# Extra matmuls of a batch moved two steps apart in a softmax attention

**Profiler page.** One profiled execution on the slowest core, in us unless ns is written; L12 is line 12 of the kernel. 1 busy time (PEld: TensorE's weight loads), 2 busy tenths in 40 slices (PEclk: granted clock), 3 DMA queues, 4 the chain that ended last, 5 costly groups with the idle time before them and its releaser, 6 DMA issues. The chain is left out here.

```text
span 1048.5 us, 18528 instructions
## 1 busy us (share of the span) xinstructions
PE 925.5 (88%) x6760; PEld 484.4 (46%) x6760; DVE 704.7 (67%) x1074; ACT 626.6 (60%) x1354; POOL 342.2 (33%) x329
## 2 busy tenths in 40 slices
PE   3947999999999999997998986798668999999997
PEld 2712344434444444436888985532123444344443
DVE  5575989897989899912333358557756677676653
ACT  2205767776878788773332322375457787877875
POOL 3110000133624420002666600255542466454300
PEclk9556979987999999998999999699779999999999
DMA  5393303040513230005777561129895999999700
GB/s 181 141 341 113 144 2 142 3 165 20 184 48 139 83 104 3 4 8 176 209 223 209 173 188 61 40 60 134 132 117 61 100 106 103 105 113 105 88 11 21
DMA packets 80607, 114.32 MB, mean 109 GB/s; under 512 B 12834, under 2 KB 57892, under 8 KB 77828
## 3 DMA queue, kind: packets, MB, share of 16 engines
q1 hardware_dynamic: 74228, 95.27, 45.0%
q0 software_dynamic: 6288, 17.86, 4.9%
HBM read 56.00 MB, written 33.57 MB: 85 GB/s over the span
## 5 line engine op out<-in xcount | busy, mean ns | idle before, releaser
L763 DVE TENSOR_REDUCE a_nmax<-quad 128x2 f32<-128x1024 f32 x256 | 303.0, 1221 | 50.1 <-PE quad L463 47.6
L643 ACT ACTIVATE a_probs<-bank 128x512 f32<-128x512 f32 x339 | 190.9, 598 | 61.8 <-PE bank L480 42.3
L1654 ACT ACTIVATE a_late<-quad 128x256 f32<-128x256 f32 (+3 forms) x512 | 180.3, 460 | 46.4 <-PE quad L1443 41.1
L492 PE MATMUL av<-a_probs,a_va 128*32 128x256 f32 x2048 | 174.3, 415 | 0.9 <-ACT a_probs L643 0.6
L1792 DVE SCALAR_TENSOR_TENSOR a_late<-a_late,const 128x512 f32<-128x512 f32 x128 | 117.1, 923 | 75.0 <-ACT a_late L1654 74.6
L463 PE MATMUL quad<-k_stack,q_stack 24*128 24x512 f32 x512 | 139.0, 541 | 12.1 <-DVE a_nmax L763 10.2
L480 PE MATMUL bank<-q_stack,k_stack 26*128 26x512 f32 x339 | 142.2, 526 | 0.2 <-DMA q_stack<-a_nparts 0.2
L643 ACT ACTIVATE a_probs<-misc 128x512 f32<-128x512 f32 x173 | 103.3, 597 | 56.0 <-PE bank L480 48.0
L1078 POOL DMA_INDIRECT expert_rows<-m_ob,m_xr x78 | 74.6, 957 | 155.0 <-DVE m_ob L1177 126.8
L1443 PE MATMUL quad<-q_stack,k_stack 96*128 96x256 bf16 (+3 forms) x512 | 104.1, 304 | 7.6 <-ACT a_late L1654 3.8
L1454 PE MATMUL av<-a_late,a_va 128*32 128x512 f32 (+3 forms) x1024 | 98.4, 457 | 9.7 <-DVE a_late L1792 9.2
(11 more groups left out here) (255 smaller groups left out, 1398.6 us busy)
## 6 DMA issues: line engine op xcount, KB each, us to landing
m_wu<-packed_weights SPq DMA_DIRECT2D x39, 384.0 KB, 3.5
spread<-a_parts SPq DMA_DIRECT2D x48, 256.0 KB
q_stack<-a_parts SPq DMA_DIRECT2D x96, 128.0 KB, 7.6
k_stack<-a_parts SPq DMA_DIRECT2D x96, 128.0 KB, 8.0
q_stack<-spread SPq DMA_DIRECT2D x8, 1024.0 KB, 5.9
k_stack<-spread SPq DMA_DIRECT2D x8, 1024.0 KB, 9.9
sorted_rows<-in_shape_constants POOLq DMA_DIRECT2D x1, 5200.0 KB, 24.9
m_xr<-sorted_rows SPq DMA_DIRECT2D x39, 130.0 KB, 2.9
```

The costliest lines, as they stand in the source:

```text
L492: last = pe.matmul(av[STRIP * j:STRIP * (j + 1), at], va[b % 2][:, kt, GH * j + c, :], probs[:, (GH * s + j) % 8, at], start=(kt == 0 and ...
L643: act.activation(probs[:, (GH * s + j) % 8, :], col_bank(n)[:, :], ACT.Exp, scale=scale).then_inc(col_free, 1)
L763: dve.tensor_reduce(nmax[quad % 2][:, at:at + 2 * TT:TT], row_slot(n)[:, :, :], AX_X, ALU.max, negate=True)\
L1654: act.activation(probs[:, (64 * b + n) % 12, kt * P:T], quad[:, n % 4, kt * P:T], ACT.Square, bias=1.0, scale=0.25)\
```

**Old kernel.**

| what | before |
|---|---|
| time, median of 3 runs (us) | 1049.62 (1040.97 to 1053.23) |
| the profiled execution: its time, its span (us) | 1050.34, 1048.5 |
| mean granted TensorE clock, share of full speed | 0.913 |
| busy over the span: PE, DVE, ACT, POOL (us) | 925.5, 704.7, 626.6, 342.2 |
| first and last read of the attention's sums, `read_o` (us) | 112.4, 468.7 |

**Task.**

```python
xn = _layernorm(x, axis=-1)                       # x: (8, 512, 128)
q, k, v = (split_heads(_binlinear(xn, W, b)) for W, b in ...)
att = jnp.einsum('bhtd,bhsd->bhts', q, k) * Dh ** (-0.5)
att = jax.nn.softmax(att, axis=-1)
y = jnp.einsum('bhts,bhsd->bhtd', att, v)
s = _binlinear(merge_heads(y), Wp, bp)
...
x = x + s * silu(mixture_of_experts(xn))          # then the second layer
```

**Change tried.** The extras of a batch move to other steps: `gather` from 1 and 2 to 1 and 3, `turn_y` from 4 to 5, `project` from 6 to 7, `q_k` from 3 and 5 to 9 and 11, `values` from 9 to 13. The routing's count moves from step 21 to step 22. The sync queue issues `spread` after the third `max_rows` of a batch rather than after the first, and `stack` after the fourth rather than after the second; ahead of the first batch the order stays as it was. The readers on ScalarE and VectorE move with the matmuls.

```diff
-        COUNT_AT = 21
+        GATHER_AT, TURN_AT, PROJECT_AT, QK_AT, VALUES_AT, COUNT_AT = (1, 3), 5, 7, (9, 11), 13, 22
...
@@ sync queue
                     if 0 <= NG * b + 2 + c < QUADS:
                         max_rows(NG * b + 2 + c)
-                    if c == 0 and b + 2 < B:
+                    if c == (2 if b >= 0 else 0) and b + 2 < B:
                         spread(b + 2, 0)
                         spread(b + 2, 1)
-                    if c == 1 and b + 2 < B:
+                    if c == (3 if b >= 0 else 1) and b + 2 < B:
                         stack(b + 2)
...
@@ TensorE
-                if t in (1, 2) and b >= 1:
-                    gather(b - 1, t - 1)
-                if t == 4 and b >= 1:
+                if t in GATHER_AT and b >= 1:
+                    gather(b - 1, GATHER_AT.index(t))
+                if t == TURN_AT and b >= 1:
                     turn_y(b - 1)
-                if t in (3, 5) and b + 2 < B:
-                    q_k(b + 2, t // 2 - 1)
-                if t == 6 and b >= 1:
+                if t in QK_AT and b + 2 < B:
+                    q_k(b + 2, QK_AT.index(t))
+                if t == PROJECT_AT and b >= 1:
                     project(b - 1)
                 if s == COUNT_AT:
                     count()
-                if t == 9 and b + 1 < B:
+                if t == VALUES_AT and b + 1 < B:
                     values(b + 1)
```

More of the change, by code:

```diff
@@ L231, in attention0 @@
                 units.append(("max", s + AHEAD, 1))
-            if s >= 16 and s % 16 in (1, 2):
-                units.append(("gather", s // 16 - 1, s % 16 - 1))
-            if s >= 16 and s % 16 == 6:
+            if s >= 16 and s % 16 in GATHER_AT:
+                units.append(("gather", s // 16 - 1, GATHER_AT.index(s % 16)))
+            if s >= 16 and s % 16 == PROJECT_AT:
                 units.append(("proj", s // 16 - 1, 0))
@@ L246, in attention0 @@
             cols += [("s", s, j) for j in range(GH)]
-            if t == 4 and b >= 1:
+            if t == TURN_AT and b >= 1:
                 cols.append(("y", b - 1, 0))
-            if t in (3, 5) and b + 2 < B:
-                cols.append(("qk", b + 2, t // 2 - 1))
-            if t == 9 and b + 1 < B:
+            if t in QK_AT and b + 2 < B:
+                cols.append(("qk", b + 2, QK_AT.index(t)))
+            if t == VALUES_AT and b + 1 < B:
                 cols.append(("v", b + 1, 0))
@@ L704, in _ @@
                     read_o(b, 0)
-                if t == 4 and b >= 1:
+                if t == TURN_AT and b >= 1:
                     read_y(b - 1)
-                if t in (3, 5) and b + 2 < B:
-                    read_qk(b + 2, t // 2 - 1)
-                if t == 9 and b + 1 < B:
+                if t in QK_AT and b + 2 < B:
+                    read_qk(b + 2, QK_AT.index(t))
+                if t == VALUES_AT and b + 1 < B:
                     read_v(b + 1)
@@ L958, in _ @@
                     maxima(s + AHEAD, 1)
-                if t in (1, 2) and b >= 1:
-                    divide(b - 1, t - 1)
-                if t == 6 and b >= 1:
+                if t in GATHER_AT and b >= 1:
+                    divide(b - 1, GATHER_AT.index(t))
+                if t == PROJECT_AT and b >= 1:
                     read_s(b - 1)
```

**After the run.** About level: a run takes 0.39% more time than it did.

| what | before | after |
|---|---|---|
| time, median of 42 runs each (us) | 1043.11 (1036.82 to 1053.23) | 1047.45 (1042.94 to 1052.56) |
| ratio after to before, 95% interval | | 1.0039 (1.0025 to 1.0053) |
| profiled execution: its time, its span (us) | 1050.34, 1048.5 | 1041.95, 1040.2 |
| mean granted TensorE clock | 0.913 | 0.923 |
| first and last `read_o` (us) | 112.4, 468.7 | 116.0, 466.1 |

The change costs 0.39%, which is 4.1 us of 1043.1 (2.6 to 5.5 us). The two profiled executions stand the other way round: the one of before is among its longest, the one of after among its shortest. They are used here stage by stage, not by their spans.

What follows compares the result with a forecast made beforehand. VectorE was taken to set the pace in plain steps. Extras saving 0.5 to 1.0 us a batch, less about 0.3, over seven batches gave net 1.5 to 5 us; some 3.5 off 1049.6 gave 1046 us, range 1037 to 1054.

Steps and rivals of the forecast that it cites:

- a gain that was to outweigh them: Attention batches: moved extras save 0.5 to 1.0 us in a batch, as TensorE regains lead in plain steps.
- the turned rows: Attention: leaving the step with the turned maxima, where two waits overlapped, gives back about 0.3 us a batch.
- VectorE sets the pace in plain steps: First layer's attention: two reductions take 2.29 us a step; TensorE is ahead by at most one unit, so extras delay VectorE.
- five extras which now stand after a plain step: Each batch of the attention: each such extra was to save 0.1 to 0.2 us of VectorE idle.
- the stacks would still be in: Sync queue: transfers eight steps later still land about 10 us ahead of the row scores reading them; no new wait.
- the sum: Seven attention batches: savings of the extras less the turned rows' cost, a net gain of 1.5 to 5 us.
- a gain of 3.5 us: Whole kernel: the net gain taken off 1049.6 us, said to be less than the spread of times before.

**Why the prediction was wrong, and what it had right.**

Two costs of about equal size make up the 4.1 us, and a gain that was to outweigh them didn't come.

The first cost lies in the first batch, and it is TensorE's clock; the prediction had no term for it. The attention begins at half clock (1.2 GHz). A plain step has scores and value weights whose matmuls use a strip of the array each, and at half clock TensorE was 100% busy with them for 30 us without the clock rising. The first batch has no gather or output yet, so its first long matmuls over the full array are the projections for a later batch (a turn of the maxima, 0.48 us once in four steps, is the only other). In all eight traces the clock rose within 5 us of the start of the first of them: at about 99 to 101 us while a full-array group stood at step 3, at about 121 to 123 us where the first stood at step 9. The kernel before with this one batch changed was 0.72% slower (0.42 to 1.01%). The change with three full-array matmul groups added at steps 3, 5 and 7 of the first batch, whose results nobody reads, and its transfers left where the change put them, was back at the time of before, ratio 0.9999 (0.9972 to 1.0027): more work, less time. The granted clock of whole executions agrees: its median was 0.919 with the change, 0.923 and 0.922 in two sets of the kernel before, and 0.930 with the added groups. The Trainium skill, page "TensorE: Matmul & The Clock Gate", section "What's actually happening", says that the clock is set by how busy the engine has been recently. As far as the profile's busy time goes the trace doesn't agree: busy 4.00 of 4.00 us at a granted clock of 0.50, stretch after stretch. Which property of the long groups counts, the whole array in one matmul or their length of some 2 us, no run separates.

The second cost is where gather, turned rows and output went, above all the turned rows. With these three alone back at their old steps the ratio was 1.0013 (0.9982 to 1.0045); with the first batch alone put back it was 1.0013 too (0.9985 to 1.0040); with both it was 0.9986 (0.9959 to 1.0013). How the 4.1 us divide can be estimated from a batch at full clock: 46.42 us before, 46.67 with the change, 46.31 with the three put back. The new steps of the three cost 0.36 us in each of seven batches, and those of projections and values save 0.11 us in each of the five later batches that have both: 2.0 us net. Some 2.1 us are left for the first batch.

Point by point:

- That VectorE sets the pace in plain steps, so that an extra group of matmuls isn't hidden: right. A half batch with two projections was 2.1 us longer than one without before (25.95 against 23.83 us), and 2.0 us after (22.44 against 20.43).
- That each of five extras which now stand after a plain step saves 0.1 to 0.2 us, 0.5 to 1.0 us in a batch, since TensorE wins back a lead in that step: this is the step of the sum that failed. It won back next to nothing. Two gather steps in a row took 7.28 us of VectorE's time before (383.96 to 391.24 us); after, two of them with a plain step between took 9.62 us (380.79 to 390.41), less 2.35 us for the plain step, again 7.27. Of VectorE's waits at the projections one fell from 0.92 to 0.77 us and the other from 0.92 to 0.90, and the one at the values went from 0.79 to 0.81. What the moved projections and values saved in all is the 0.11 us a batch above. The 0.92 against 0.79 us from which the saving was read came behind different groups, a projection and the values.
- That the turned rows, taken out of a step that already has the turned maxima, cost about 0.3 us: right in kind and size. Four steps with both took 10.51 us apart and 10.21 us together, and seven batches make 2.1 us. Without the gain the net of this stage is a loss.
- That the stacks would still be in about 10 us ahead of their readers: right. The stack issued at 339.21 us had 17.7 us to its reader and a median landing of 8.2 us. The later transfers cost nothing that shows: with them in place in all later batches, and the rest put back, the kernel was not slower than before.
- What the sum left out, at nothing and without a reason: the granted clock. In the page before it stands at 5 of 10 ahead of the attention and at 6 in the slice that holds its start and the first projection; the sum took every batch alike. From the first turned maxima to the first projection at step 9 took 32.7 us after, at half clock throughout, and 29.8 us with the three groups added, though these are 4.3 us of matmuls.
- The forecast of 1046 us with a range of 1037 to 1054 holds the measured 1047.45, and it is within 1% as was held likeliest. That it came so near is luck: it was reckoned from a median of three runs, 1049.62, where 42 runs give 1043.11, and a start 6.5 us too high made up for a gain of 3.5 us that was a loss of 4.1.

Open: with the first batch alone changed the kernel lost 7.5 us (4.4 to 10.5). Its mean granted clock was low in all ten executions, 0.905 to 0.915 against 0.911 to 0.936 of the kernel before, so the loss goes with the clock; but by the eighth step of the second batch its trace was only 1.8 to 3.0 us behind the two traces of before. That trace has a stretch at half clock from 228 to 249 us, which one trace of before has too and the other has not. Whether the order of the first batch makes it likelier wasn't settled.

**What to carry to other kernels.**

Before moving full-array matmuls out of a stage made of narrow ones, look at the granted clock of that stage: an extra can be what raises it, and a busy TensorE is no sign that the clock is up (busy 4.00 of 4.00 us at a granted clock of 0.50 here). Spacing extras apart wins only where the engine has room to run ahead in between; here, with two slots between TensorE and VectorE, a plain step won back next to nothing (0.11 us a batch over the projections and the values, none at the gathers). Two waits that overlap in one step are a gain already; pulled apart they are paid twice (10.51 against 10.21 us for four steps here).

**What was unexpected of the hardware.**

The granted clock stayed at 0.50 while TensorE was busy 4.00 of 4.00 us, from 88 to about 120 us in the kernel after. It also fell while TensorE stayed busy for most of the time: in the first trace of before, from 1.00 to 0.50 within 124 to 128 us, with TensorE busy 3.66 and 3.62 us in the last two stretches of 4 us, behind the values at 115.00 us, with only scores, value weights and turned maxima in between, and it rose again with the gather at 141 us. In the second trace of the same kernel it fell only in 136 to 140 us. So the fall isn't at a fixed place, while the first rise came within 5 us of the start of the first long full-array group in all eight traces. And the time of an execution goes with its mean clock: among 31 executions of the kernel before, the seven at 0.920 or less had a median of 1046.04 us, the five at 0.930 or more 1035.44 us.
